# A cross-attention, MLP and experts kernel: other engines for the opening's splits, and a tail whose norms' scales move behind the products

**Trace summary.** The page is one execution under the profiler, slowest core; times in us unless marked ns, Lnnn a source line. Parts: engine busy times, 40 slices in busy tenths (PEclk is TensorE's granted clock), DMA queues, the critical chain, the costliest instruction groups (busy, mean ns, idle before and its releaser), DMA issues.

```text
span 2066.0 us, 40455 instructions
## 1 busy us (share of the span) xinstructions
PE 1995.0 (97%) x15011; PEld 1588.1 (77%) x15011; DVE 1493.5 (72%) x1568; ACT 1063.7 (51%) x1266; POOL 45.8 (2%) x31
## 2 busy tenths in 40 slices
PE   5999999999999999999999999999999999995888
PEld 4887778777787778777787778777787778772876
DVE  5677777777777777777777777777777777768766
ACT  2455555555555555555555555555555555554551
POOL 8000000000000000000000000000000000000000
PEclk8999999999999999999999999999999999997889
DMA  4554444544445444454454444544445445436120
GB/s 154 124 128 113 119 100 106 132 111 110 103 112 132 103 108 114 112 126 101 101 130 112 118 100 107 132 110 110 105 112 132 102 107 116 112 87 262 70 104 10
DMA packets 111654, 234.74 MB, mean 114 GB/s; under 512 B 20065, under 2 KB 21761, under 8 KB 104321
## 3 DMA queue, kind: packets, MB, share of 16 engines
q1 hardware_dynamic: 111618, 234.29, 45.5%
HBM read 77.95 MB, written 0.54 MB: 38 GB/s over the span
## 4 chain that ended last, share of the span: by engine, by line
PE 95%; DVE 3%; ACT 1%; DMA 1%; issue 0%; SPq 0%; ACTq 0%; DVEq 0%
PE ps L563 26%; PE ps L566 26%; PE ps L593 19%; PE ps L605 17%; PE ps L782 2%; PE ps L838 2%; PE ps L760 1%; DVE early_r L1095 1%; DMA arena<-in_wq 1%; PE ps L870 1%; PE ps L554 0%; DVE arena L1116 0%; DVE early L1159 0%; ACT arena_r L962 0%; PE ps L859 0%
## 5 line engine op out<-in xcount | busy, mean ns | idle before, releaser
L1116 DVE TENSOR_TENSOR arena<-arena 128x1024 f32<-128x1024 f32 x392 | 480.3, 1225 | 388.4 <-ACT arena L899 367.7
L899 ACT ACTIVATE arena<-ps 128x1024 f32<-128x1024 f32 x392 | 380.8, 1024 | 468.6 <-PE ps L593 387.7
L1116 DVE TENSOR_TENSOR arena<-arena,probs_high 128x1024 f32<-128x1024 f32 x392 | 480.0, 1225 | 57.3 <-ACT probs_high L899 32.4
L593 PEld LDWEIGHTS ps<-q_stack,k_stack 97*128 97x128 f32 x3136 | 421.3, 190 | 66.4 <-issue 41.2
L593 PE MATMUL ps<-q_stack,k_stack 97*128 97x256 f32 x3136 | 450.4, 286 | 0.8 <-ACT arena L899 0.8
L899 ACT ACTIVATE probs_high<-ps 128x1024 f32<-128x1024 f32 x392 | 379.8, 1023 | 115.1 <-DVE arena L1116 79.0
L566 PE MATMUL ps<-ctx_high,w_split 128*128 128x512 f32 x1568 | 394.5, 394 | 0.6 <-DVE k_split L1101 0.6
L563 PE MATMUL ps<-w_split,ctx_high 128*128 128x512 f32 x1568 | 392.8, 392 | 0.0
L566 PEld LDWEIGHTS ps<-ctx_high,w_split 128*128 128x128 f32 x1568 | 283.1, 190 | 51.8 <-DVE k_split L1101 0.8
L563 PEld LDWEIGHTS ps<-w_split,ctx_high 128*128 128x128 f32 x1568 | 281.7, 189 | 50.6
L906 ACT ACTIVATE k_split<-ps,small 128x512 fp32r<-128x512 f32 x196 | 134.9, 688 | 262.9 <-PE ps L566 262.9
(11 more groups left out here) (211 smaller groups left out, 770.9 us busy)
## 6 DMA issues: line engine op xcount, KB each, us to landing
k_stack<-k_split SPq DMA_DIRECT2D x1176, 128.0 KB, 2.5
staging<-in_ctx SPq DMA_DIRECT2D x49, 1024.0 KB, 5.6
wup<-in_wup SPq DMA_DIRECT2D x1, 4096.0 KB, 15.1
wgate<-in_wgate SPq DMA_DIRECT2D x1, 4096.0 KB, 13.8
wdown<-in_wdown SPq DMA_DIRECT2D x1, 4096.0 KB, 25.0
wup<-in_wproj SPq DMA_DIRECT2D x2, 2048.0 KB, 10.2
wgate<-in_wproj SPq DMA_DIRECT2D x1, 2048.0 KB, 8.0
oproj<-in_oproj SPq DMA_DIRECT2D x1, 2048.0 KB, 13.4
```

Of the source, the lines that this page charges most:

```text
L593: mm = pe.matmul(ps[:, 2 * (s % 2) + j // 2, (j % 2) * T:(j % 2 + 1) * T], stk[0:STACK, HG * g + j, kt * P:(kt + 1) * P], q_stk[0:STACK, H ...
L899: act.activation(probs(s), ps[:, 2 * (s % 2):2 * (s % 2) + 2, :], ACT.Exp, scale=SCALE).then_inc(exp_done, 1)
L1116: v.tensor_tensor(acc[:, HG * g:HG * (g + 1), :], acc[:, HG * g:HG * (g + 1), :], probs(s), ALU.add).then_inc(summed, 1)
```

**Starting point.**

- median of 3 executions: 2068.64 us (2067.62 to 2071.47)
- the profiled execution: 2067.7 us, span 2066.0 us, granted clock 0.983
- busy in the span: PE 97%, DVE 72%, ACT 51%, POOL 2%
- PE busy, 30 to 42 us: 0.39 of 12 us, granted clock 0.57
- PE busy, 42 to 67 us: 24.39 of 25 us, granted clock 0.86
- PE busy, 67 to 1849 us: 1782 of 1782 us, granted clock 1.00
- PE busy, 1876 to 1893 us: 9.56 of 17 us, granted clock 0.87
- PE busy, 1893 to 1921 us: 8.45 of 28 us, granted clock 0.56
- PE busy, 1921 to 1992 us: 70.59 of 71 us, granted clock 0.96
- PE busy, 1992 to 2005 us: 5.32 of 13 us, granted clock 0.59
- PE busy, 2005 to 2066 us: 53.09 of 61 us, granted clock 0.92

**Task.**

```python
x = x + xattn(layernorm(x), ctx)          # q,k,v,o projections, softmax over 25088 keys
# second layer, on layernorm(x):
y = rmsnorm(z, norm_w);  x = z + conv3(y) + scan(tanh(a), b * y)
z = rmsnorm(x, mlp_norm_w)
out = x + (silu(z @ w_gate + b_gate) * (z @ w_up + b_up)) @ w_down + b_down
# third layer, on layernorm(x):
rw = gating(h)                            # normalized h @ sim, at least 2 of 16 experts
q, k, v = [einsum('bte,bted->btd', rw, einsum('btc,ecd->bted', h, p)) for p in (q_proj, k_proj, v_proj)]
mixed = causal_attention(q, k, v)[:, :, None, :] * rw[..., None]
out = einsum('bted,edc->btc', mixed, o_proj)
```

**Patch.** In the opening the query weights are loaded first. ScalarE makes the high parts of the first two context blocks and VectorE the low parts; two of the four padded copies of q go to ScalarE; a row of ones comes by DMA; one more key product stands ahead of the first sample scores. GpSimd clears `acc` after the copies and splits two chunks of the MLP's up weights in the last block.

In the last block the last four sums of exponentials are made by TensorE, straight into the denominators, with a picking matrix that puts all of them on one bank. One reciprocal is taken, and TensorE spreads its rows again. The flag is made after the first scale. The layer norm and the first RMS norm come from one variance with one root. The MLP's own norm is applied to the products of each slice, by one VectorE operation per slice, so its sum of squares is made behind the first slice. The experts' products are made from centred activations, with the norm's scale in the routing weights; the logits follow the first expert product. The gate and down weights load in two parts each.

```diff
-STEPS = [("K", 0), ("K", 1), ("S", 0), ("K", 2), ("S", 1), ("K", 3), ("S", 2), ("V", 0), ("S", 3), ("V", 1), ("M", 0),
+STEPS = [("K", 0), ("K", 1), ("K", 2), ("S", 0), ("K", 3), ("S", 1), ("S", 2), ("V", 0), ("S", 3), ("V", 1), ("M", 0),
+LO_AFTER = [("K", 1), ("K", 2), ("K", 3), ("V", 0)]
...
 # SyncE
+            sp.dma_start(wq_sb, wq_d.rearrange("(c p) n -> p c n", p=P)).then_inc(wq_loaded, 16)
             sp.dma_start(wk_sb, wk_d.rearrange("(c p) n -> p c n", p=P)).then_inc(wk_loaded, 16)
             sp.dma_start(staging[:, 0], ctx_rows((0, 0))).then_inc(ctx_loaded[0], 16)
-            sp.dma_start(wq_sb, wq_d.rearrange("(c p) n -> p c n", p=P)).then_inc(wq_loaded, 16)
...
 # GpSimd
-            split(first_run, (0, 0))
-            pool.wait_ge(wv_hi_done, 1)
-            pool.tensor_tensor(w_vl, wv_sb, w_vh.bitcast(F32), ALU.subtract).then_inc(wv_lo_done, 1)
-            pool.memset(stk[3 * DH:STACK, :, :].bitcast(F32), 1.0).then_inc(ones_row_set, 1)
-            pool.memset(acc, 0.0).then_inc(acc_zeroed, 1)
-            split(first_run, (0, 1))
+            pool.wait_ge(q_padded, HG)
+            pool.wait_ge(q_lo_done, 1)
+            for g in range(G):
+                pool.memset(acc[:, HG * g:HG * (g + 1), :], 0.0).then_inc(acc_zeroed, 1)
+            for ch in range(2):
+                pool.wait_ge(hi_done["wup"], ch + 1)
+                up_lo(ch).then_inc(lo_done["wup"], 1)
...
-            pool.tensor_tensor(zT, zT, state, ALU.add).then_inc(state_added, 1)
...
 # ScalarE
+            def opening_hi(n, c):
+                act.activation(context((0, n), 0)[:, c], staging[:, n, c], ACT.Copy).then_inc(ctx_hi_done, 1)
...
+            for j in (2, 3):
+                act.activation(q_pad[j * DH:(j + 1) * DH, j:HEADS:HG, :], qT[j * DH:(j + 1) * DH], ACT.Copy
+                               ).then_inc(q_padded, 1)
...
 # VectorE, opening
+            def opening_lo(n, c):
+                v.wait_ge(ctx_hi_done, CT * n + c + 1)
+                v.tensor_tensor(context((0, n), 1)[:, c], staging[:, n, c], context((0, n), 0)[:, c].bitcast(F32),
+                                ALU.subtract).then_inc(ctx_lo_done, 1)
...
 # TensorE, last block and after it
+            def denominators(g, j, exps, first=False):
+                return pe.matmul(ps[j * DH:(j + 1) * DH, DENS, 0:T], pick[:, g, :], exps, start=first, stop=True,
+                                 skip_group_check=True)
...
+                                if s // KT == G - 1:
+                                    for j in range(HG):
+                                        mm = denominators(G - 1, j, probs(s)[:, j, :])
...
+                pe.wait_ge(dens_inverted, r.before + 1)
                 for g in range(G):
-                    pe.wait_ge(summed, SLOTS * (r.past + NB - 1) + KT * (g + 1))
                     for j in range(HG):
-                        mm = pe.matmul(ps[j * DH:(j + 1) * DH, g, 0:T], ones[:, 0:DH], acc[:, HG * g + j, :], start=True,
-                                       stop=True, skip_group_check=True)
+                        row = j * DH + g
+                        mm = pe.matmul(ps[j * DH:(j + 1) * DH, g, 0:T], ident[:, row:row + 1].to_broadcast([P, DH]), r_den,
+                                       start=True, stop=True, skip_group_check=True)
...
 # VectorE, after the last block
+                v.reciprocal(r_den, ps[:, DENS, 0:T]).then_inc(dens_inverted, 1)
...
-                    v.reciprocal(r_den[:, g, :], ps[:, g, 0:T]).then_inc(dens_inverted, 1)
...
+                    v.tensor_tensor(attnT[:, g, :], ps[:, g, 0:T], attnT[:, g, :], ALU.mult).then_inc(attn_normed, 1)
+                    if g == 0 and r is first_run:
+                        v.wait_ge(within_counted, 1)
+                        v.tensor_scalar(flag[0:1, 0:1], ps[0:1, DENS, T:T + 1], float(P), None, ALU.is_lt
+                                        ).then_inc(flag_ready, 1)
...
 # VectorE, the MLP's norm and slices
-            for c in range(CT):
-                v.scalar_tensor_tensor(zzT[:, c, :], xinT[:, c, :], par("mlp_w")[:, c:c + 1], rinv, ALU.mult,
-                                       ALU.mult).then_inc(zz_ready, 1)
...
+            v.reciprocal(rinv, rinv).then_inc(rinv_ready, 1)
...
+                v.tensor_tensor(scaled[:, f % 2], ps[:, 4 + f % 2, :].rearrange("p (half q) -> p half q", half=2),
+                                rinv.rearrange("p (o q) -> p o q", o=1).to_broadcast([P, 2, T]), ALU.mult
+                                ).then_inc(scaled_up, 1)
...
 # TensorE, the MLP's slices
+                if f == 0:
+                    sum_squares()
+                if f == 1:
+                    turn_sum()
...
 # VectorE, the experts
+            chained(v.tensor_tensor(in_weights, weights, along_experts(rstd3), ALU.mult))
```

More of the change, by code:

```diff
@@ L196, in perceiver_layer @@
         xinT = zT
[L197 to L200, removed]
+        squares = by_channel(early[:, 2])
+        rinv = arena[:, 7168:7168 + T]
+        scaled = x_sb[:, :, :].rearrange("p i (half q) -> p i half q", half=2)
         zz_hi, zz_lo = by_channel(early_r[:, 0]), by_channel(early_r[:, 3])
-        up_hi = [arena_r[:, at:at + 4096].rearrange("p (c n) -> p c n", c=CT) for at in (0, 8192)]
+        up_hi = [arena_r[:, at:at + 4096].rearrange("p (c n) -> p c n", c=CT) for at in (8192, 0)]
         down_hi = staging_r
@@ L276, in __init__, with sums @@
                 self.past_loads = (before * ((NB + 1) // 2), before * (NB // 2))
+                self.past_sums = before * ADDED
             def count(self, b):
                 return number(b) + self.past
+            def sums(self, b):
+                return SLOTS * number(b) + self.past_sums
         first_run, again = Run(0), Run(1)
@@ L412, in move @@
                 sp.wait_ge(v_made, KT * (r.past + NB))
+                for two in range(G // 2):
+                    sp.wait_ge(stacked[two], 16 * STACK_DMAS * (r.past + NB))
+                halves = [slice(0, FF // 2), slice(FF // 2, FF)]
+                sp.dma_start(wup[:, :, halves[0]], wup_d.rearrange("(c p) n -> p c n", p=P)[:, :, halves[0]]
+                             ).then_inc(tail_loaded["wup"], 16)
                 sp.dma_start(wo_sb, wo_d.rearrange("(c p) n -> p c n", p=P)).then_inc(tail_loaded["wo"], 16)
+                sp.dma_start(wup[:, :, halves[1]], wup_d.rearrange("(c p) n -> p c n", p=P)[:, :, halves[1]]
+                             ).then_inc(wup_rest_loaded, 16)
             move(first_run)
-            for two in range(G // 2):
-                sp.wait_ge(stacked[two], 16 * STACK_DMAS * NB)
-            sp.dma_start(wup[:, :, :], wup_d.rearrange("(c p) n -> p c n", p=P)).then_inc(tail_loaded["wup"], 16)
             with general_path(sp):
+                sp.wait_ge(lo_done["wup"], 2)
                 sp.wait_ge(pad_set_again, 1)
@@ L512, in _ @@
                 pool.wait_ge(all_rounded, NB)
-                pool.memset(stk[3 * DH:STACK, :, :].bitcast(F32), 1.0).then_inc(ones_row_set, 1)
-                pool.wait_ge(ones_row_set, 2)
+                pool.memset(stk[3 * DH:STACK, :, :].bitcast(F32), 1.0).then_inc(ones_row_set, 16)
+                pool.wait_ge(ones_row_set, 32)
                 split(again, (0, 0))
                 split(again, (0, 1))
+                for ch in range(2):
+                    pool.wait_ge(up_hi_again, ch + 1)
+                    up_lo(ch).then_inc(up_lo_again, 1)
             pool.memset(before[:, :, :], 1.0).then_inc(before_set, 1)
@@ L548, in _ @@
             mm.then_inc(x_turned, 1)
+            pe.wait_ge(ones_set, 1)
+            pe.wait_ge(sim_squared, 1)
+            for c in range(CT):
+                mm = pe.matmul(ps[:, 6, 0:EXPERTS], ones[:, :], route_squares[:, c, :], start=(c == 0),
+                               stop=(c == CT - 1))
+            mm.then_inc(sim_summed, 1)
             pe.wait_ge(xnT_copied, 1)
@@ L627, in begin @@
                         project(r, (0, 0), kind, n, start_bank(kind, n))
[L629 to L632, removed]
+                if r is again:
+                    pe.wait_ge(acc_zeroed, 2 * G)
+                    open_sums(acc)
                 pe.wait_ge(v_done, KT * (r.past + 1))
@@ L650, in attend_block @@
                                     scores(r, b, s)
-                            weighted_sum(r, b, 2 * k)
-                            weighted_sum(r, b, 2 * k + 1)
+                            for s in (2 * k, 2 * k + 1):
+                                weighted_sum(r, b, s)
+                                if s // KT == G - 1:
+                                    for j in range(HG):
+                                        mm = denominators(G - 1, j, probs(s)[:, j, :])
+                            if k == 0:
+                                pe.wait_ge(summed, r.sums(b))
+                                sum_denominators(G - 1, True)
+                            elif k in (3, 5, 7):
+                                g = (k - 3) // 2
```

(104 more changed lines are left out.)

296 lines of the change are left out of this document (157 added, 139 removed).

**Effect.** The kernel now needs 1.2% less time.

The changed kernel took 2044.3 us (median of four executions, 2041.53 to 2046.58) beside 2068.13 us for the kernel before on the same chip: 23.8 us less, a ratio of 0.988 with a 95% interval of 0.9866 to 0.9894. That is faster, as forecast, but 10 us above the forecast 2034 us and 0.3 us above the upper end of its range. The profiled execution took 2044.4 us, with a span of 2042.7 us and a granted clock of 0.992 (0.983 before).

The account below looks back on a forecast made before the run. TensorE was taken to bound the loop over the context, which the change leaves alone. Opening 17 us and tail 16 us were summed as 33 to 35 us off 2068.64, giving 2034 us, range 2026 to 2044.

Parts of the forecast that it names:

- The opening, forecast 17 us: Opening, first 67 us: 12 us of wait gone, about 2 for earlier query weights, 3 for low-clock work; 17 us off.
- TensorE's 12.27 us wait: Opening: TensorE's wait until 41.61 us for four padded copies of q, counted as gone, 12 us.
- 2 were counted for the loads: Opening: the earlier query weights were to save about 2 us.
- From the reciprocal to the norm, forecast 7 us: Tail, first reciprocal to statistics of x1: one reciprocal and a flag read during the projection take 7 us off.
- Norm, convolution, entry of the MLP, forecast 3, 2 and 8 us: Tail: dropping second norm's pass 3 us, convolution without GpSimd's sum 2, first sum of squares behind first MLP products 8.
- a further VectorE operation per slice costs about 2 us: MLP: the added VectorE operation per slice was counted as a loss of about 2 us.
- 3 us on the sums and transposes moved among the products: MLP: sums and transposes now standing among its products were counted as a loss of some 3 us.
- The prediction's own counter-case: VectorE's added operation plus splits delay each of 16 MLP slices 2.3 us, opening wins nothing: 2072 us; slower 0.02.
- The experts, forecast 1 us won: Experts: first product starts earlier, but sums wait for routing weights, then run back to back on VectorE; 1 us won.

**Why the prediction was right in its direction and put the gain 10 us too high.**

**The main cause.** The kernel is 23.8 us faster for two reasons. A rearranged opening, in which VectorE's copies of q no longer stand behind GpSimd's fills, starts the loop 15.9 us earlier (first scores at 51.13 us in place of 67.07). And the flag is made and read during the projection instead of behind it: with that alone undone the kernel took 2051.88 us, 7.6 us more, and reached the first MLP product 7.1 us later after the reciprocal. The other changes of the tail about cancel. The kernel was 33.4 us ahead at the first MLP product; then 8.9 us were given back inside the MLP and 1.1 us in the experts. The norm's scale, moved behind the products, put a further operation per slice into VectorE's queue, and TensorE had to wait for that queue.

**The sum.** The forecast's terms up to the first MLP product (17 us for the opening, then 7, 3, 2 and 8) add up to 37 us, of which 33.4 came. All its terms add up to 33 us; the 34.6 us that lie between 2068.64 and 2034 went beyond them. At the last addition the lead was 23.35 us. The 9.7 us between 33 and this arose in the MLP (3.9), in the experts (2.1), from the reciprocal to the first MLP product (3.8) and in the opening (1.1), while 1.2 us more than forecast were won between the first scores and the reciprocal.

**The opening, forecast 17 us: 15.9 measured.** The forecast laid TensorE's 12.27 us wait on the four copies of q that VectorE made in 16.42 us while GpSimd was splitting and filling. In the trace of the kernel before, two of these copies end half a microsecond after a GpSimd fill, that of the row of ones (L492) and that of the sums (L496). The fills in the timeline, then the copies in the chain that ended last:

```profile
28.12 7.36 POOL L492 MEMSET k_stack<- 1x8192 f32 x1
...
35.53 3.94 POOL L496 MEMSET arena<- 128x4096 f32 x1
```

```profile
28.64 7.38 DVE early_r L1095
...
36.05 3.97 DVE early_r L1095
```

In the changed kernel VectorE's two copies take 0.68 us each. With one fill of a single partition put back on GpSimd, a copy took 6.46 us, ended as the fill ended, and the first scores came 5.30 us later. The Trainium skill, "SBUF — State Buffer", "Who interferes with whom", states that a VectorE copy or cast that uses two ports and a GpSimd instruction exclude each other for a whole instruction; the 6.46 us agree.

With all of GpSimd's opening work put back, and the new order of loads, copies and products kept, the first scores came at 56.98 us, 5.9 us later than in the changed kernel and still 10.1 us earlier than before. In that run q is ready sooner than before, and VectorE's two copies of it (1.78 and 1.64 us) are done ahead of the fill, so the new order by itself keeps the long holds away. Of the 10.1 us, 3.1 lie ahead of the first sample scores (41.61 us before, 38.52 in that run), and 7.0 between them and the first scores of the loop (25.46 us before, 18.46), where one key product fewer is left and TensorE's granted clock is 1.00, where it was 0.86 after a wait of 12 us. How these 10.1 us divide among the order of the loads, the sharing of the copies and the third key product was not measured.

The parts of the 17 us were less exact than the sum. The wait was counted as gone; TensorE still waits 2.60 us for VectorE there, behind the second key product. The first keys came 3.8 us earlier (19.83 us in place of 23.62), where 2 were counted for the loads.

**From the reciprocal to the norm, forecast 7 us: 5.3 measured, and the flag won it.** The forecast shared it between the single reciprocal and the early flag. With the flag alone put back behind the projection the kernel took 2051.88 us, 7.6 us more, and the stretch was 18.3 us long, against 16.9 before the change (1.4 us of it are the additions that make x1, which stood behind the flag in that run). There the projection ended 10.8 us after the reciprocal, against 11.2 us after the first of four before the change, so the single reciprocal alone saved about 0.4 us. In that run VectorE stood still for 5.75 us between writing the flag and its next operation, and the gate weights are only asked for after it.

**The last four sums on TensorE.** The forecast gave them no term. They save VectorE four additions, 5.2 us, yet the reciprocal came only 0.86 us sooner after the first sum of the last block (20.22 us against 21.08). The products for these sums now stand in TensorE's last block, and VectorE waits 4.37 us for the last of them.

**Norm, convolution, entry of the MLP, forecast 3, 2 and 8 us: 11.0 us together, not 13.** From the statistics to the first MLP product it was 28.24 us before and 17.27 after. The largest part is the sum of squares, no longer ahead of the products: with the MLP's norm put back ahead of them the first product came 7.45 us later. What the dropped pass of the norm and the convolution won one by one was not measured.

**The step that failed: "a further VectorE operation per slice costs about 2 us".** The forecast put 2 us on this operation and 3 us on the sums and transposes moved among the products: 5 us in all, where the stage lost 8.9. The sums and transposes took 1.89 and 1.03 us on TensorE, close to their 3 us. So the mis-sized term is the operation: about 6 us in place of 2 (an estimate, 8.9 less 2.9). TensorE stood idle for 4.31 us in the stage, each time until VectorE was done; the rest is time in which its products took longer, and no run takes that apart. On VectorE the slice with a split of weights takes 4.78 us: the scaling, 0.58 us until ScalarE returns it, the product, 0.48 us until ScalarE returns its high part, the low part, and the 2.29 us split. That is more than the 4.26 us of TensorE's step in the kernel before, and VectorE does these in order. VectorE also came to the slices late, since it waited 6.32 us for the sum of squares and the first scaling started 9.8 us after the first product. With the norm put back ahead, the MLP took 69.9 us instead of 79.5, and the whole way from the reciprocal to the last addition was the same (180.6 against 180.7 us), although TensorE's clock fell in that run's experts' stage and not in the changed kernel's: this part of the change is worth nothing, or less. With one 2.29 us split moved into that 6.32 us wait, the last product came 1.9 us sooner. The prediction's own counter-case named this mechanism, at 2.3 us in every slice, and gave it little weight; the 6 us are about 0.4 us a slice.

**The experts, forecast 1 us won: 1.1 us lost.** The forecast saw that the sums wait for the routing weights. It missed that the logits, now behind the first product, bring those weights later: the first weighting came 23.7 us after the MLP's last product, 21.1 us before. With the logits put back first, the weighting came 2.4 us sooner and the first product 6.0 us later, and the stage was the same within 0.24 us (72.0 against 72.3): either order leaves one engine late.

**What to carry to other kernels.**

Taking an operation off the path in front of a stage by applying it inside the stage is only a gain if the engine that applies it has the time there; add up that engine's whole queue per step, with its waits for other engines, and compare it with the step of the engine that is meant to be the limit. Before that, look for what every engine must read or wait for between two stages: here the flag, a single number, was worth more than the three reciprocals saved beside it. And while VectorE makes copies that something waits for, keep GpSimd idle, or order the copies ahead of its instructions, even if such an instruction touches one partition only.

**What the runs showed of the hardware that was not expected.**

A GpSimd fill of one partition with 8192 elements (6.93 us) held a VectorE copy on 32 partitions for 6.46 us (0.68 us without it); the forecast had named GpSimd's splitting and filling together, with no price for a fill of one partition.

TensorE's speed after a short wait differed between executions. In the experts' stage it waited about 2.5 us for VectorE in four kernels. In the changed kernel (2.60 us) the next four products took 1.18 us and the granted clock stayed at 1.00 from 2010 to 2018 us; with the one split moved ahead (2.60 us) it was the same. With the norm put back ahead (2.59 us) and with the late flag (2.52 us), the four products took about 2.05 us, at a mean clock of 0.83 and 0.84 around them. Rows of the kernel with the late flag:

```profile
2018.22 0.89 PE L886 MATMUL ps<-ident,wdown 128*64 128x128 f32 x4 [2.52 <-DVE wdown L1516]
2018.76 2.05 PE L921 MATMUL ps<-wgate_r,arena_r 128*128 128x512 f32 x4
```

The last two weightings stand 5.44 us apart in the changed kernel, 6.98 and 7.08 us in these two. After a wait of nearly the same length the stage thus took some 1.5 us more in two kernels, each seen in one execution; why was not found.
